# Sparse expert layer: expert weights loaded in whole blocks, small weights loaded behind the first row reads, more low parts made ahead of the tiles

### Which function is being tuned?

```python
x = x + 0.5 * ffn(layernorm(x), ...)     # first pass
x = x + attn(layernorm(x), ...)          # 16 heads, 4 groups, window of 128
x = x + 0.5 * ffn(layernorm(x), ...)     # second pass, the same weights

def ffn(x, ...):
    topk_idx, topk_w = route(x, router_w, bias)   # 2 of 8 experts for each row
    for gw, uw, dw, cwe in experts:               # 176 hidden columns each
        acc = acc + cwe[:, None] * (silu(x @ gw.T) * (x @ uw.T) @ dw.T)
    return acc + shared_mlp(x)                    # 352 hidden columns
```

### Which lines change?

Four things are changed. The gate and up weights of the routed experts are kept as one array over all 1408 hidden columns and are loaded in 11 whole blocks of 128 columns, instead of 18 pieces cut at the experts' borders. In the first pass the load of the attention weights (1216 KB) and two small ones are issued behind the first eight reads of sorted rows, and the pad row behind expert 0's loads. Five experts' low parts instead of three are made ahead of the tiles, the second addition of the shared result is moved ahead of the tiles too, and ScalarE makes all eight high parts ahead of them. TensorE finishes the shared product before it waits for the row numbers and runs 12 and 3 filler products instead of 5 (13 in the second pass).

```diff
-READY = 3
+READY = 5
-                graw = sb("graw", [P, E, 2 * EG], F32, raw_stack)
+                graw = sb("graw", [P, 2 * HC, E * I_MOE], F32, raw_stack)
...
+        def new_blocks(e):
+            return [b for b in expert_blocks(e) if not e or b not in expert_blocks(e - 1)]
+
+        def gate_up_of(w, e):
+            return w[:, :, e * I_MOE:(e + 1) * I_MOE]
...
-            def load_gate_up(e, there):
-                for b, r, n, o in expert_runs(e):
+            def load_gate_up(e):
+                for b in new_blocks(e):
                     src = w_blocks[:, SH_BLOCKS + b, 0:GU].rearrange("p (q n) -> p q n", q=2 * HC)
-                    dst = graw[:, e, :].rearrange("p (q n) -> p q n", q=2 * HC)
-                    sp.dma_start(dst[:, :, o:o + n], src[:, :, r:r + n]).then_inc(there, 16)
+                    sp.dma_start(graw[:, :, b * P:(b + 1) * P], src).then_inc(s_gb[b], 16)
...
+            def load_small():
+                sp.dma_start(wsm[:, 0:C_RW], w_small[:, 0:C_RW]).then_inc(s_small, 16)
+                sp.dma_start(kinds[:], row_kind).then_inc(s_const, 16)
+                sp.dma_start(obias[:], out_bias.partition_broadcast(P)).then_inc(s_const, 16)
...
                     sp.dma_start(xg[:, s % XG, :], xg_dram[bass.ds(at[s], P), :]).then_inc(s_xg[s % XG], 16)
+                    if f == 0 and s == XG - 1:
+                        load_small()
...
             for e in range(E):
                 load_expert(e)
-            sp.dma_start(wsm[:, 0:C_RW], w_small[:, 0:C_RW]).then_inc(s_small, 16)
-            sp.dma_start(kinds[:], row_kind).then_inc(s_const, 16)
-            sp.dma_start(obias[:], out_bias.partition_broadcast(P)).then_inc(s_const, 16)
-            sp.wait_ge(s_padrow, 1)
-            sp.dma_start(xg_dram[EMPTY:EMPTY + P, :], padrow[:]).then_inc(s_pre, 16)
+                if e == 0:
+                    sp.wait_ge(s_padrow, 1)
+                    sp.dma_start(xg_dram[EMPTY:EMPTY + P, :], padrow[:]).then_inc(s_pre, 16)
             routed(0)
...
-                for e in range(3, 6):
+                for e in range(3, E):
                     weights_high(f, e)
...
-                    if i in (0, 2):
-                        weights_high(f, 6 + i // 2)
...
-                down(f, 1, range(3))
-                keep_clock(5 + 8 * f, bank[6])
+                down(f, 1)
+                keep_clock(12, bank[6])
                 pe.wait_ge(s_row, f + 1)
                 pe.wait_ge(s_tab, f + 1)
                 expert = load_numbers(mybir.EngineType.PE, tabi, NS, E - 1, "a count of experts, cut off at the last one")
                 turn_rows(f, 0)
-                down(f, 1, range(3, 4))
+                keep_clock(3, bank[6])
                 turn_rows(f, 1)
...
                 for e in range(1, READY):
                     weights_low(f, e)
+                    if e == 2:
+                        add_shared(f, 1)
                 rows_low(f, 0)
...
-                    if i == 0:
-                        add_shared(f, 1)
                     hidden_low(f, i)
                     if READY + i < E:
                         weights_low(f, READY + i)
```

More of the change, by code:

```diff
@@ L140, in macaron_kernel @@
             with ExitStack() as raw_stack:
-                graw = sb("graw", [P, E, 2 * EG], F32, raw_stack)
-            gul = sb("gul", [P, E, 2 * EG], F32R, ffn_stack)
-            guh = sb("guh", [P, E, 2 * EG], F32R, ffn_stack)
+                graw = sb("graw", [P, 2 * HC, E * I_MOE], F32, raw_stack)
+            gul = sb("gul", [P, 2 * HC, E * I_MOE], F32R, ffn_stack)
+            guh = sb("guh", [P, 2 * HC, E * I_MOE], F32R, ffn_stack)
             act_h = sb("act_h", [P, 2, HALF], F32, ffn_stack)
@@ L236, in macaron_kernel @@
         s_scb = [sem(f"s_scb{b}") for b in range(TT // 2)]
-        s_gr = [sem(f"s_gr{e}") for e in range(E)]
+        s_gb = [sem(f"s_gb{b}") for b in range(RT_BLOCKS)]
         s_shh = sem("s_shh")
@@ L348, in expert_runs, with expert_blocks @@
             return runs
+        def expert_blocks(e):
+            return range(e * I_MOE // P, ((e + 1) * I_MOE - 1) // P + 1)
+        def new_blocks(e):
+            return [b for b in expert_blocks(e) if not e or b not in expert_blocks(e - 1)]
+        def gate_up_of(w, e):
+            return w[:, :, e * I_MOE:(e + 1) * I_MOE]
         def down_pieces(e):
@@ L364, in load_numbers @@
             return numbers
-        N_EW = [len(expert_runs(e)) + sum(1 + c for _, _, _, c, _ in down_pieces(e)) for e in range(E)]
+        N_EW = [sum(1 + c for _, _, _, c, _ in down_pieces(e)) for e in range(E)]
         def y_uses(f, r, s):
@@ L386, in _ @@
             sp.dma_start(sraw[:, 2, :], w_blocks[:, 2, :]).then_inc(s_w[2], 16)
-            def load_gate_up(e, there):
-                for b, r, n, o in expert_runs(e):
+            def load_gate_up(e):
+                for b in new_blocks(e):
                     src = w_blocks[:, SH_BLOCKS + b, 0:GU].rearrange("p (q n) -> p q n", q=2 * HC)
-                    dst = graw[:, e, :].rearrange("p (q n) -> p q n", q=2 * HC)
-                    sp.dma_start(dst[:, :, o:o + n], src[:, :, r:r + n]).then_inc(there, 16)
+                    sp.dma_start(graw[:, :, b * P:(b + 1) * P], src).then_inc(s_gb[b], 16)
             def load_expert(e):
-                load_gate_up(e, s_ew[e])
+                load_gate_up(e)
                 for b, r, n, c, o in down_pieces(e):
@@ L494, in _ @@
             for e in range(E):
-                load_gate_up(e, s_gr[e])
+                load_gate_up(e)
             routed(1)
@@ L679, in expert_high @@
             def expert_high(e):
+                for b in new_blocks(e):
+                    act.wait_ge(s_gb[b], 16)
+                act.activation(gate_up_of(guh, e), gate_up_of(graw, e), ACT.Copy)
                 act.wait_ge(s_ew[e], 16 * N_EW[e])
-                act.activation(guh[:, e, :], graw[:, e, :], ACT.Copy)
                 act.activation(dnw[:, e, :, 0, :], draw[:, e, :, 1, :], ACT.Copy).then_inc(s_eh, 1)
             def gate_up_high(e):
-                act.wait_ge(s_gr[e], 16 * len(expert_runs(e)))
-                act.activation(guh[:, e, :], graw[:, e, :], ACT.Copy).then_inc(s_eh, 1)
+                for b in new_blocks(e):
+                    act.wait_ge(s_gb[b], 32)
+                act.activation(gate_up_of(guh, e), gate_up_of(graw, e), ACT.Copy).then_inc(s_eh, 1)
             def split_small(k):
@@ L939, in gate_up, with down @@
                     product(bank[4 + 2 * (k % 2) + m], left, right).then_inc(sm, 1)
-            def down(f, t, part=range(4)):
+            def down(f, t):
                 pe.wait_ge(s_hl, STEPS * f + SH_BLOCKS * (t + 1))
-                for tt in part:
+                for tt in range(4):
                     if t and tt == 2:
@@ L950, in down @@
                     i = product(dst, left, right)
-                if part[-1] == 3:
-                    i.then_inc(s_down, 1)
+                i.then_inc(s_down, 1)
             def logits(f, h):
@@ L1001, in expert_gate_up @@
                 left = [[v[:, s % 2, c * P:(c + 1) * P] for c in range(HC)] for v in (th, tl)]
-                right = [[w[:, bass.ds(e, 1), :].rearrange("p a (u c n) -> p c (a u) n", u=2, c=HC)[:, c] for c in range(HC)]
-                         for w in (guh, gul)]
+                planes = [w[:].rearrange("p (u c) (x n) -> p c u x n", c=HC, x=E) for w in (guh, gul)]
+                right = [[w[:, c, :, bass.ds(e, 1), :].rearrange("p u a n -> p u (a n)") for c in range(HC)] for w in planes]
                 product(bank[4 + s % 2][:, 0:EG], left, right).then_inc(s_gu, 1)
@@ L1442, in expert_low @@
                 dve.wait_ge(s_eh, e + 1)
-                dve.tensor_tensor(gul[:, e, :], graw[:, e, :], guh[:, e, :].bitcast(F32), ALU.subtract)
+                dve.tensor_tensor(gate_up_of(gul, e), gate_up_of(graw, e), gate_up_of(guh, e).bitcast(F32), ALU.subtract)
                 dve.tensor_tensor(dnw[:, e, :, 1, :], draw[:, e, :, 1, :], dnw[:, e, :, 0, :].bitcast(F32), ALU.subtract).then_inc(s_el, 1)
@@ L1447, in gate_up_low @@
                 dve.wait_ge(s_eh, E + e + 1)
-                dve.tensor_tensor(gul[:, e, :], graw[:, e, :], guh[:, e, :].bitcast(F32), ALU.subtract).then_inc(s_el, 1)
+                dve.tensor_tensor(gate_up_of(gul, e), gate_up_of(graw, e), gate_up_of(guh, e).bitcast(F32), ALU.subtract).then_inc(s_el, 1)
             def weights_low(f, e):
```

### Where does the old version spend its time?

How to read it: one execution, slowest core, us unless ns; L and a number is a source line. 1 busy time by engine, 2 the same in 40 slices (tenths; PEclk the granted TensorE clock), 3 DMA queues, 4 the chain that set the end, 5 groups by cost and what they waited for, 6 DMA issues and landing times.

```text
span 352.7 us, 6953 instructions
## 1 busy us (share of the span) xinstructions
PE 301.9 (86%) x1874; PEld 250.5 (71%) x1879; DVE 270.8 (77%) x740; ACT 197.9 (56%) x606; POOL 177.4 (50%) x251
## 2 busy tenths in 40 slices
PE   7997918789999998969899999699999979999900
PEld 2775907689995466857688787487788868999800
DVE  4989814986677798589899999789878749766646
ACT  2566604557763018579888887765374436566500
POOL 7247701567675026295565566434067415777720
PEclk9999987999999999989999999988999999999975
DMA  6968953133321602344454333770022541442246
GB/s 213 238 173 240 323 163 102 35 95 116 93 80 56 239 2 60 100 95 99 112 117 102 90 76 82 158 187 2 1 76 93 197 121 43 128 119 65 92 148 237
DMA packets 60437, 42.03 MB, mean 119 GB/s; under 512 B 28907, under 2 KB 55279, under 8 KB 60272
## 3 DMA queue, kind: packets, MB, share of 16 engines
q1 hardware_dynamic: 56656, 33.12, 35.3%
q0 software_dynamic: 3744, 8.47, 6.4%
HBM read 21.54 MB, written 13.60 MB: 100 GB/s over the span
## 4 chain that ended last, share of the span: by engine, by line
PE 31%; DVE 23%; POOL 11%; SPq 11%; issue 10%; DMA 6%; ACT 6%; POOLq 0%; DVEq 0%; ACTq 0%
PE psum L921 11%; POOL y_dram L571 6%; PE psum L1032 5%; SPq L398 5%; ACT prob L834 4%; SPq L392 3%; POOL xg_dram L553 3%; PE psum L1025 3%; DVE psum L1574 3%; DVE nmax L1577 3%; PE psum L1153 2%; DVE x L1481 2%; DMA xg_dram<-padrow 2%; POOL yi L565 2%; PE psum L1161 2%
## 5 line engine op out<-in xcount | busy, mean ns | idle before, releaser
L571 POOL DMA_INDIRECT y_dram<-y,yi x46 | 49.6, 1079 | 41.3 <-ACT y L728 20.0
L629 POOL TENSOR_SCALAR_AFFINE_SELECT pcur<-pall 128x512 fp32r<-128x512 f32 x64 | 41.9, 657 | 39.2 <-ACT pall L851 24.6
L834 ACT ACTIVATE prob<-psum,nmax 128x128 f32<-128x128 f32 x128 | 45.3, 367 | 12.5 <-DVE nmax L1577 12.5
L553 POOL DMA_INDIRECT xg_dram<-xa,idx x32 | 34.0, 1063 | 31.3 <-DVE idx L1382 22.4
L1025 PE MATMUL psum<-dnw,uh 128*128 x184 | 38.9, 304 | 0.8 <-DVE uh L1475 0.5
L1458 DVE TENSOR_TENSOR tl<-psum,th 128x256 fp32r<-128x256 f32 x46 | 19.5, 424 | 24.2 <-ACT th L707 23.6
L921 PE MATMUL psum<-guh,th 128*128 x92 | 33.9, 369 | 3.5 <-DVE tl L1458 3.5
L1032 PE MATMUL psum<-zeros 128*128 128x512 bf16 x134 | 32.7, 398 | 1.8 <-POOL zeros L507 1.5
L714 ACT ACTIVATE sg<-psum 128x176 f32<-128x176 f32 x46 | 14.6, 318 | 27.5 <-PE psum L921 27.5
L921 PE MATMUL psum<-guh,tl 128*128 x92 | 29.9, 325 | 0.0
L921 PE MATMUL psum<-gul,th 128*128 x92 | 29.8, 324 | 0.0
(11 more groups left out here) (255 smaller groups left out, 915.7 us busy)
## 6 DMA issues: line engine op xcount, KB each, us to landing
xg<-xg_dram SPq DMA_DIRECT2D x46, 130.0 KB, 2.1
yab<-y_dram SPq DMA_DIRECT2D x8, 512.0 KB, 5.0
qring<-qs SPq DMA_DIRECT2D x64, 64.0 KB, 2.0
xg_dram<-padrow SPq DMA_DIRECT2D x17, 130.0 KB, 10.3
graw<-w_blocks SPq DMA_DIRECT2D x8, 256.0 KB, 3.3
kring<-keys SPq DMA_DIRECT2D x14, 128.0 KB, 2.3
wsm<-w_small SPq DMA_DIRECT2D x1, 1216.0 KB
sraw<-w_blocks SPq DMA_DIRECT2D x3, 384.0 KB, 5.4
```

The source lines that it names most:

```text
L553: pool.indirect_dma_start(xg_dram, bass.IndirectOffsetOnAxis(ap=idx[:, a, t:t + 1].bitcast(U32), axis=0), xa[:, t, :], None, bounds_check= ...
L571: pool.indirect_dma_start(y_dram, bass.IndirectOffsetOnAxis(ap=yi[:, s:s + 1].bitcast(U32), axis=0), y[:, s % YR, :], None, bounds_check=T ...
L629: pool.affine_select(out=pcur[:, s, w, :].rearrange("p (h q) -> p h q", h=QG), in_=pall[:, s, w, :].rearrange("p (h q) -> p h q", h=QG), c ...
L834: i = act.activation(prob[:, s, h * P:(h + 1) * P], bank[2 * s + h // 2][:, lo:lo + P], ACT.Exp, bias=nmax[:, s, h:h + 1], accum_out=psums ...
```

### How long did it take before?

| what | before |
| --- | --- |
| median of three runs | 356.84 us |
| profiled execution, its own time / span | 354.48 us / 352.7 us |
| TensorE, matmul | 301.9 us busy (86%) |
| VectorE | 270.8 us (77%) |
| ScalarE | 197.9 us (56%) |
| GpSimd | 177.4 us (50%) |
| mean granted clock of TensorE | 0.958 |
| DMA packets, of them under 512 B | 60437, 28907 |
| row numbers written (VectorE, first pass) | end of the operation at 35.66 us |
| last row scatter of the first pass, issue on GpSimd | 42.35 us, 0.97 us long |
| first read of sorted rows issued, first pass | 51.05 us |
| last product of the first pass ends on TensorE | 109.8 us |
| one tile on TensorE late in the first pass | 2.0 us |
| one tile on GpSimd late in the second pass | 2.0 us |

### What did the forecast say?

The first sparse pass was taken to be bound first by how soon sorted rows can be read back, then by VectorE making low parts between tiles. 3.7 + 4.0 + 1.8 = 9.5 us off 356.84 gave 347.3 us, range 343.5 to 351.0.

### Did it help?

Change in run time: -3.4%.

The changed kernel takes 344.7 us (median of four runs, 342.16 to 347.45) against 356.58 us before: ratio 0.9664, 95% interval 0.9616 to 0.9713, or 12.0 us less (10.2 to 13.7). The profiled execution took 347.45 us and counts as a slow run beside the other three (342.16 to 345.14 us, median 344.26), so in what follows stages are compared and not whole spans.

The account below looks back on a forecast made before the run.

Parts of the forecast that it names:

- The reads wait for fills: First sparse pass, SyncE's queue: with fills no longer behind small weights, reads start near 47.3 instead of 51.05 us; 3.7 us.
- TensorE keeps its clock: Start of the first-pass tiles: TensorE no longer idles seven microseconds, granted clock stays near 1 instead of 0.60; about 1 us.
- The addition and two weight steps leave the tiles: First-pass tiles: an addition (1.20 us) and two weight steps (2.4 us) leave VectorE; 4.6 us with the clock, 4 kept.
- The second pass gains 1.8 us ahead of its first product: Second pass: an addition of 0.82 us and a weight step of about 0.9 us leave before its first product; 1.8 us.
- The slower side: First pass: 1.2 MB load behind the first eight row reads delays later reads and product scatters; about 358.5 us, chance 0.02.

### Why was the prediction right, and where its sum was off?

The kernel became 12 us faster (356.58 to 344.7 us). The main cause is that the first sparse pass reads its sorted rows and runs its tiles sooner: from the last row scatter's issue to the last product scatter it takes 61.46 us instead of 69.01, 7.55 us less. The second pass comes 1.79 us sooner from its first read to its first product scatter, but not all of that lasts (4 below). Most of the 7.55 us, 4.2 to 5.4, comes from the loads: with only the loads changed that stretch is 63.57 us, and with the loads alone put back it is 65.66 us, and the time goes from 344.7 to 350.48 us. The rest, 2 to 3 us, comes from the work of VectorE and ScalarE moved ahead of the tiles, and only together with TensorE's new order.

1. *The reads wait for fills that stand behind 1.3 MB of small weights, and then the row scatter ends last: 3.7 us.* The mechanism was right in the main and the size low. The fills landed in 2.6 us instead of 10.3, SyncE waited last for the row scatter, and the read was issued 3.96 us after the last scatter's issue, where the second pass before had shown 4.02 us [in its chain of waits]. The prediction added the 4.02 us to the end of that issue (43.3 us); they run from its start (42.35 us). So the term is 8.70 - 3.96 = 4.74 us. What was wrong is that the slow landing of the fills was put down to the small loads alone: with only them put back ahead of the fills the kernel took 347.02 us (ratio 0.9708), with only the 18 pieces put back 346.27 us (0.9679), and neither can be told from the changed kernel's 0.9664 (0.9616 to 0.9713); with both and the pad row put back, 350.48 us (0.9814). From the last row scatter's issue to the first product scatter it takes 14.74 us with the small loads put back, 15.06 with the pieces and 19.99 with both, against 15.03 in the changed kernel and 21.52 in the kernel before. In the changed kernel SyncE waits 5.7 us for the row numbers, and that slack covers either half. After the change the queue no longer decides when the first tile starts: the chain runs through TensorE's shared product from 33.93 to 48.28 us and then through VectorE, though the first rows were asked for at 47.86 us.

   That the scatters, issued by GpSimd on their own queue, landed in 3.7 us instead of 7.5 when SyncE's queue was shorter agrees with the Trainium skill, "Trainium Kernel Development and Optimization", Key Constraints, which says that the queues of all issuing engines share the same 16 DMA engines. The Trainium skill, "DMA: Bandwidth & Descriptors", Specifications, says that transfers below 512 B are done as read-modify-write and miss the full rate; packets under 512 B fell from 28907 to 14347, but with the pieces back the time moved by no more than the runs vary, so no run here shows a cost of it.

2. *TensorE keeps its clock, about 1 us.* Right: the granted clock at the start of the tiles went from 0.60 to 1.00, and the stretch from the first read to the first product scatter is 1.4 us shorter with the loads alone (11.41 us instead of 12.82), though no run shows how much of that is the clock's. The reason was half right. TensorE stood idle 7.73 us before; with the loads alone and the old five fillers it was idle 2.47 us and the clock stayed at 1.00, while with twelve fillers and the old loads it was idle 3.56 us and the clock was 0.76. The earlier read did it, the fillers not by themselves.

3. *The addition and two weight steps leave the tiles: with the clock 4.0 us in all.* Too high. From the first read to the last product scatter the first pass gained 2.81 us, 1.75 up to the first product scatter and 1.06 behind it. From the first to the last product scatter it took 47.49 us before and 46.43 after, where 22 tiles at 2.0 us are 44: only 3.5 us were to be had, and three weight steps are still there. What left the tiles was put ahead of them, where the addition and two low parts take from 48.31 to 52.40 us and delay the first tile by part of what the earlier read gave. With VectorE's and ScalarE's split alone put back, the stretch from the last row scatter's issue to the last product scatter is 63.45 us, 2.0 us more, and the time 349.67 us.

4. *The second pass gains 1.8 us ahead of its first product.* Right up to there: from its first read to its first product scatter 11.35 us became 9.56, and with the loads alone it is 11.32. But the sum counts it in full, and it doesn't all last. From the last row scatter's issue to the last product scatter the second pass took 59.88 us before and 59.32 in the changed kernel, 0.6 us less, and 58.1 to 59.0 us in the three variants that share its VectorE split and TensorE order, 0.9 to 1.8 less. In the changed kernel reads wait there for product scatters to land before a buffer is free again, which the chain of waits of the kernel before doesn't show among these tiles (chain, 260 to 360 us: start, length, what):

```profile
294.16 4.70 DMA y_dram<-y,yi
299.01 2.20 DMA xg<-xg_dram
...
304.74 2.68 DMA y_dram<-y,yi
```

5. *What the prediction left out.* It named the move of the last quarter of the shared product nowhere. That move, with its fillers, gives nothing by itself that the stages show (first pass 63.45 us with it and 63.57 without, both with the new loads and three low parts ahead). But with TensorE's order alone put back the kernel took 354.58 us (ratio 0.9955), 9.9 us more than the changed one. The addition, now ahead of two low parts, waits on VectorE for a product which TensorE makes only after the first row read: 4.0 us of VectorE's work fall behind the read in the first pass and 2.9 us in the second, and TensorE idles 3.95 us and restarts at half clock (its products 0.29 us apart instead of 0.16). The sum came out because the diff had this move.

6. *The slower side, later reads held up by the 1.2 MB load behind the first eight.* It didn't come: the load landed in 6.9 us, by 58.8 us, before the ninth read was issued at 61.57 us. A product scatter that landed late (5.11 us, from 75.88 us) came when this load was long over.

By stages the traces give 4.74 + 2.81 + 1.79 = 9.3 us, where the forecast was 3.7 + 4.0 + 1.8 = 9.5. That these two sums agree so well is partly luck: the reads gave 1.0 us more than forecast and the tiles 1.2 us less. Nor are these stages the whole run. In the same two profiled executions the part up to the last row scatter of the first pass took 1.55 us longer in the changed kernel, the stretch from the last product scatter of the first pass to the last row scatter of the second took 165.10 us instead of 166.12, and from there to the end both took 75.2 us. Together that is 7.0 us, the difference of the spans of 352.7 and 345.7 us.

The medians differ by 11.9 us, 4.9 more than these two spans: the profiled execution before was 2.1 us under its median and the changed one 2.75 us above. In which stages these 4.9 us lie stays open. The later start is a part of it: the changed kernel's profile has a granted clock of 0.91 over its first 20 us, where each of the others has 1.00, and issues its first row scatter at 23.23 us, the others at 21.25 to 21.96. The stretch between the passes took 166.3 to 170.0 us in the variants. Two of them load weights in 18 pieces in it (168.25 and 169.98 us), but so does the kernel before (166.12), so a single profile doesn't settle an amount of this size.

### What carries over to other kernels?

When a load on a shared queue is moved behind an urgent one, look how much slack is in front of the urgent one: two changes that each clear the way don't add up. When work is moved ahead of a stage on an in-order engine, follow what each moved instruction waits for: if its producer comes after the stage's first input in its own engine's order, everything behind it is held up, and the move costs more than it was to bring. Such a pair of moves has to be made together, and undoing one of them tells more than adding the other.

### What was not expected of the hardware?

- The landing of the scatter on GpSimd's queue depended on what SyncE had issued: a median of 7.5 us before, 7.6 with the loads put back, 5.8 with only the small loads ahead, 3.7 in the changed kernel.
- The granted clock from 51 to 58 us was 1.00 where TensorE had been idle for 2.47 us before its first tile (the loads alone) or not at all (the changed kernel), 0.76 after 3.56 us and 0.60 after 7.73 us. It was 0.70 where 1.83 us of idle time was followed by one of 3.95 us, most of it inside the stretch.
